# VectorE adds the gathered rows of all four tiles of a group in one instruction

### Which function is being tuned?

```python
z = jnp.concatenate([h[src], h[dst], edge_feat], axis=1)      # 100,000 x 266
g = jax.nn.sigmoid(z @ gate_w + gate_b)
c = jax.nn.softplus(z @ cand_w + cand_b)
m = g * c
agg = jax.ops.segment_sum(m, src, num_segments=h.shape[0])    # 6,250 x 128
...
agg_bn = (agg - mean) * jax.lax.rsqrt(var + BN_EPS) * bn_gamma + bn_beta
return jax.nn.softplus(h + agg_bn)
# and outside: x = _layernorm(x + layer(x))
```

### What was edited?

Before, VectorE adds the gathered rows of tiles 0 to 2 of a group (768 columns). For the fourth tile TensorE adds them in PSUM by a product with the identity matrix, and ScalarE copies the result from PSUM to SBUF. After, VectorE adds all four tiles (1024 columns) in one instruction, which waits for `z_done` and the gather; TensorE no longer waits for the gather; ScalarE's Abs waits for `z_added`.

```diff
@@ ScalarE
                     if live(base, u, 3):
-                        act.wait_ge(*((logs_ready, s * 3 + (n - 9)) if n else (last_z_copied, s - 2)))
+                        if n == 0:
+                            after(act, parts_ready, s - 4)
+                        act.wait_ge(*((logs_ready, s * 3 + (n - 9)) if n else (z_added, s - 2)))
                         nc.scalar.activation(to[:, b, :], source[:, b, :], function, **scaling).then_inc(logs_ready, 1)
...
-                if live(base, u, 3):
-                    after(act, parts_ready, s - 4)
-                    act.wait_ge(z_added, s - 2)
-                    nc.scalar.copy(z[:, b, LAST_Z], z_ps[:, b, LAST_Z]).then_inc(last_z_copied, 1)
@@ VectorE
                     dve.wait_ge(gathered[r], fills(base, u, 3, 16 * G))
-                    dve.wait_ge(z_full, s - 2)
+                    dve.wait_ge(z_done, s - 2)
                     after(dve, parts_ready, s - 4)
-                    v.tensor_tensor(z[:, b, 0:(G - 1) * D2], z_ps[:, b, 0:(G - 1) * D2],
-                                    dst_rows[:, r, 0:G - 1, :].rearrange("p j d -> p (j d)"), ALU.add).then_inc(z_added, 1)
+                    v.tensor_tensor(z[:, b, :], z_ps[:, b, :],
+                                    dst_rows[:, r, :, :].rearrange("p j d -> p (j d)"), ALU.add).then_inc(z_added, 1)
@@ TensorE
-                if live(base, u, 3):
-                    b, r = (u - 3) % 2, (u - 3) % RING
-                    pe.wait_ge(gathered[r], fills(base, u, 3, 16 * G))
-                    pe.matmul(z_ps[:, b, LAST_Z], ident[:, :], dst_rows[:, r, G - 1, :], start=False, stop=True).then_inc(z_full, 1)
...
                     after(pe, z_added, s - 3)
-                    after(pe, last_z_copied, s - 3)
...
-                                           stop=k == 2 and j < G - 1)
+                                           stop=k == 2)
                     mm.then_inc(z_done, 1)
```

More of the change, by code:

```diff
@@ L126, in gnn_kernel @@
         tile_block = sb("tile_block", [1, GROUPS, G])
-        LAST_Z = slice((G - 1) * D2, G * D2)
         BITS = (NB - 1).bit_length()
@@ L224, in gnn_kernel @@
         gathered = [sem(f"gathered{i}") for i in range(RING)]
-        (hot_ready, turned, hot_t_ready, z_done, z_full, last_z_copied, z_added, logs_ready, parts_ready, gate_ready,
+        (hot_ready, turned, hot_t_ready, z_done, z_added, logs_ready, parts_ready, gate_ready,
          message_ready, summed, agg_added) = mk(
-            "hot_ready", "turned", "hot_t_ready", "z_done", "z_full", "last_z_copied", "z_added", "logs_ready", "parts_ready",
+            "hot_ready", "turned", "hot_t_ready", "z_done", "z_added", "logs_ready", "parts_ready",
             "gate_ready", "message_ready", "summed", "agg_added")
```

### What did one profiled run look like?

How to read it: one execution, slowest core, us unless ns; L and a number is a source line. 1 busy time by engine, 2 the same in 40 slices (tenths; PEclk the granted TensorE clock), 3 DMA queues, 4 the chain that set the end, 5 groups by cost and what they waited for, 6 DMA issues and landing times.

```text
span 2458.8 us, 35666 instructions
## 1 busy us (share of the span) xinstructions
PE 1168.4 (48%) x7453; PEld 910.1 (37%) x7454; DVE 1223.5 (50%) x2633; ACT 1133.0 (46%) x2062; POOL 1676.0 (68%) x1710
## 2 busy tenths in 40 slices
PE   2004112333322333332247777777777777777660
PEld 1002001111111111111136666666666666666540
DVE  6999700000000000000037777777777777777678
ACT  1002000111111111111148888888888888888745
POOL 1002877777777777777777777777777777777735
PEclk9999999999999999999999999999999999999975
DMA  4101000000000000000023333433333333333541
GB/s 190 53 27 70 12 13 16 23 22 22 21 22 23 23 23 23 23 19 22 21 76 112 112 114 113 113 113 114 113 111 113 111 114 109 113 114 112 102 76 52
DMA packets 119438, 170.63 MB, mean 69 GB/s; under 512 B 31180, under 2 KB 89850, under 8 KB 118266
## 3 DMA queue, kind: packets, MB, share of 16 engines
q0 software_dynamic: 64960, 121.97, 18.8%
q1 hardware_dynamic: 52682, 34.54, 4.6%
q10 hardware_dynamic: 1776, 13.91, 1.3%
HBM read 134.16 MB, written 36.07 MB: 69 GB/s over the span
## 4 chain that ended last, share of the span: by engine, by line
POOL 57%; issue 26%; SPq 7%; DMA 3%; DVE 3%; PE 2%; ACT 0%; POOLq 0%; DVEq 0%; ACTq 0%
POOL records L426 30%; POOL ranking L434 27%; SPq L310 4%; SPq L311 3%; DMA x_in<-in_x_dram 1%; DMA ranking<-dst_table,rec 1%; DMA rec<-records 1%; DVE agg L858 0%; DVE hot L874 0%; DVE rstd L834 0%; SPq L309 0%; DVE agg L841 0%; DVE agg L870 0%; PE z_ps L908 0%; PE z_ps L907 0%
## 5 line engine op out<-in xcount | busy, mean ns | idle before, releaser
L434 POOL DMA_INDIRECT ranking<-dst_table,rec x832 | 838.8, 1008 | 258.4 <-issue 251.4
L426 POOL DMA_INDIRECT records<-stage,stage_row x782 | 764.9, 978 | 242.7 <-issue 238.2
L587 ACT ACTIVATE shared<-shared 128x1024 f32<-128x1024 f32 x624 | 668.8, 1072 | 0.2
L766 DVE TENSOR_TENSOR hot<-hot,src_parts 128x256 f32<-128x256 f32 x38 | 16.2, 425 | 761.7 <-ACT src_parts L552 761.7
L1017 PE MATMUL z_ps<-src_parts,ranking 128*128 x2496 | 390.2, 279 | 0.0
L791 DVE TENSOR_TENSOR shared<-z_ps,ranking 128x768 f32<-128x768 f32 x208 | 199.1, 957 | 262.8 <-PE z_ps L998 262.6
L998 PE MATMUL z_ps<-ranking,ident 128*128 128x256 f32 x416 | 145.8, 432 | 275.7 <-DMA ranking<-dst_table,rec 275.7
L1017 PEld LDWEIGHTS z_ps<-src_parts,ranking 128*128 128x128 bf16 x2496 | 250.3, 100 | 32.6 <-issue 0.2
L809 DVE SCALAR_TENSOR_TENSOR shared<-shared 128x1024 f32<-128x1024 f32 x208 | 253.7, 1220 | 0.2
L784 DVE TENSOR_TENSOR agg<-agg,sum_ps 128x128 f32 x832 | 232.9, 280 | 4.9 <-DVE agg L784 4.9
L1015 PE MATMUL z_ps<-w_stack,attr_t 128*128 128x256 bf16 x832 | 232.7, 280 | 0.0
(11 more groups left out here) (167 smaller groups left out, 1920.3 us busy)
## 6 DMA issues: line engine op xcount, KB each, us to landing
records<-hot ACTq DMA_DIRECT2D x8, 1664.0 KB, 13.4
rec<-records SPq DMA_DIRECT2D x208, 64.0 KB
ranking<-dst_table,rec POOLq DMA_INDIRECT x832
records<-stage,stage_row POOLq DMA_INDIRECT x782, 2.1
dst_table<-dst_out SPq DMA_DIRECT2D x49, 128.0 KB, 1.7
shared<-in_edge_attr_dram SPq DMA_DIRECT2D x1, 3879.5 KB
x_in<-in_x_dram SPq DMA_DIRECT2D x48, 64.0 KB, 1.9
out_dram<-agg SPq DMA_DIRECT2D x6, 448.0 KB
```

Of the source, the lines that this page charges most:

```text
L426: pool.indirect_dma_start(out=records, out_offset=bass.IndirectOffsetOnAxis(ap=stage_row[:, h, c:c + 1], axis=0), in_=stage[:, h, c, :], i ...
L434: pool.indirect_dma_start(out=dst_rows[:, r, j, :], out_offset=None, in_=dst_table, in_offset=bass.IndirectOffsetOnAxis(ap=rec[:, r, j, DS ...
L587: nc.scalar.activation(to[:, b, :], source[:, b, :], function, **scaling).then_inc(logs_ready, 1)
```

### How long did it take before?

| | before |
|---|---|
| median of 3 runs | 2456.18 us |
| span of the profiled execution | 2458.8 us |
| GpSimd busy | 1676.0 us (68%) |
| VectorE busy | 1223.5 us (50%) |
| TensorE busy | 1168.4 us (48%) |
| ScalarE busy | 1133.0 us (46%) |
| chain that ended last, by line | POOL L426 30%, POOL L434 27%; "issue" 26% in all |

### What happened to the run time?

Change in run time: +3.8%.

The kernel takes 2549.59 us after the change (median of 4 runs, 2547.56 to 2551.46) against 2456.09 us before (4 runs, 2455.22 to 2456.7). It is slower: the ratio is 1.038, 95% interval 1.0365 to 1.0395.

A forecast was written before the change was run, and what follows sets the result against it. GpSimd's gathers were taken to set the pace; stalls growing 0.76 us over 208 groups gave 158 us, cut by jitter to about 140 us, hence 2596 us, range 2435 to 2640.

The forecast's parts named there:

- GpSimd sets the pace, and the removed work is worth next to nothing: GpSimd's 832 gathers bound the kernel; the removed identity product and ScalarE's copy were worth about 1 us, at the last group.
- VectorE's maximum moves 0.51 us forward: In each group the addition ends 0.51 us sooner, moving the maximum from 0.36 us after a gather's start to about 0.1 before.
- a held gather ends some 0.82 us after VectorE's instruction: A gather begun during VectorE's maximum seems to wait for its end, then need 0.82 us more; one such took 1.91 us.
- the 1.07 us of the usual fourth gather: In the usual group before the change, the maximum starts 0.36 us after the gather, which takes only 1.07 us.
- the present loss: Mean gather stall before the change: 0.24 us a group, from 1008 against 948 ns, four times.
- the 140 us: Predicted added time from gather stalls: 0.76 x 208 = 158 us, about 140 us after jitter spares some groups.
- jitter of the landings: Variation in when gathered rows land, claimed to spare some groups the stall, taking 158 us to about 140 us.
- the phase stays: A stalled gather also lands later, so VectorE keeps its place against GpSimd; mean stall about 1.0 us a group.
- open to the stall until 0.13 us after its start: A gather loses up to 1 us if VectorE's maximum is running about 0.13 us after the gather's start.
- The strongest way to the other side: VectorE starts some 0.2 us later, the maximum falls behind the sensitive moment, stalls vanish: 35 us saved, 2421 us.
- the extra waits: VectorE's added waits after the change, which could make its start some 0.2 us later than the forecast took it.
- the rivals: Follow-up explanations: VectorE's longer addition costs the time (A); gathers wait for records, or TensorE's lower clock does it (B).

### Why was the prediction right in its direction and mechanism, and one term too large?

**The main cause.** The kernel became 93.5 us slower (2549.59 against 2456.09 us) because VectorE's line 806, a maximum and addition of 1024 columns with both operands in SBUF, now runs when GpSimd starts the fourth gather of a group (each of the 208 groups has four, and GpSimd's gathers set the pace). A gather held by it took 1.89 us in the mean instead of 0.95. 142 of 832 gathers were over 1.5 us after the change, 10 before. The sum of all stalls (durations beyond 0.945 us) went from 53.4 to 140.6 us, and the gathers with the idle time between them grew by 87.9 us where the span of the profiled execution grew by 87.0. The runs show it: with a copy of 128 columns that nobody uses (0.28 us) put ahead of that instruction on VectorE, the changed kernel took 2423.83 us, 126 us less than without the copy and 1.5% less than the kernel before; with that instruction cut to 128 columns, and so the rest of its result left out, it took 2419.27 us.

**That GpSimd sets the pace, and the removed work is worth next to nothing.** Right. The identity product and ScalarE's copy are gone, ScalarE is busy 59 us less, and none of it shows in the time: the gathers alone account for the whole growth of the span. With the addition cut to three of the four tiles as well (0.27 us less in each group, the fourth tile's rows left out), the kernel took 2557.08 us, no less than with it.

**That VectorE's maximum moves 0.51 us forward, from 0.36 us behind the start of the fourth gather to about 0.1 us ahead of it.** Right, though 0.36 less 0.51 is 0.15 us ahead by the forecast's own numbers. The median over the 208 groups went from 0.38 us behind to 0.10 us ahead, a move of 0.48 us. The addition begins when the rows land and takes 1224 ns (1.22 us forecast).

**That a held gather ends some 0.82 us after VectorE's instruction.** Right: 0.81 to 0.84 us in all 151 cases after the change in which line 806 held a gather. The Trainium skill, page "SBUF — State Buffer", section "Who interferes with whom", says that a VectorE instruction with two SBUF inputs contends with a GpSimd instruction that reads SBUF. The same page of the Trainium skill, section "Summary: rules for kernel authors", says that the second of the two to issue is blocked until the first finishes. For the gathers the trace agrees: one started 0.09 us after the maximum waits (1.94 us), one started 0.16 us ahead of it doesn't (0.95 us with one more copy), and one started during the addition, which has one operand in PSUM, takes 0.95 us (205 of them after the change). For VectorE it doesn't: with one more copy 190 of the 208 maxima begin while a gather runs, and they take 1.22 us (1.25 at most), as they do alone.

**What held the gathers before the change.** The forecast set the 1.07 us of the usual fourth gather beside the maximum that begins 0.36 us behind it, and named no other instruction. In fact the comparison, which also has two SBUF operands, held it: the gather ended 0.82 us after the comparison. A maximum that begins after a gather costs that gather nothing. The sum wasn't hurt, as it took 0.24 us a group as the present loss, wherever it came from.

**The term that was mis-sized: how many groups stall, and so the 140 us.** The forecast took about 1.0 us of stall for every group, less 0.24 us of present loss, 158 us in all, and let jitter of the landings spare enough groups to make 140. Measured: 87 us of added stalls, 0.68 us a group in all instead of about 1.0. A held gather was sized well, at 0.94 us. The step that failed is that the phase stays: it stays for six groups and then goes for two. Of the first six of each eight groups 139 of 156 fourth gathers were held, of the last two 1 of 52. Jitter isn't what spares those two. In them VectorE's addition starts 0.20 or 0.21 us after the rows land (14 landings in the chain that ended last) instead of 0.02 or 0.03 us (3 landings at the other places), because, by that chain, VectorE's sequencer passes its waits for `z_done` and `parts_ready` only after the landing. So the maximum is 0.2 us later too, and the gather is the first to start. By an estimate from these rows, the 52 groups at 0.94 us each are 49 us, nearly the whole gap between 140 and 87.

The forecast also took a gather to be open to the stall until 0.13 us after its start, where the moment that counts is the start itself. After the change there were 47 fourth gathers for which the maximum began between 0.02 us ahead and 0.13 us behind, and none took over 0.95 us; with one more copy there were 122, and none took over 0.96 us. Where it began 0.04 us ahead or earlier, every one was held.

**The strongest way to the other side.** The forecast said that if VectorE came some 0.2 us later, the maximum would fall just behind the sensitive moment and the time would be 2421 us. In the changed kernel that is just what happens, by the extra waits that the forecast named, but in two groups of eight only. When one copy made every group later by about 0.2 us, the time was 2423.83 us. The sum behind that alternative was sound.

**What the rivals left.** TensorE's granted clock fell from 0.99 to 0.91 in the stage, but the addition waited 284.4 of its 293.3 us for the gathers and 7.9 us for TensorE, so the clock isn't in the chain. Why VectorE's waits come after the landing in just two groups of eight wasn't tried. Eight groups are one pass of its loop, but no run shows that the loop is the cause.

### What carries over to other kernels?

Where GpSimd issues indirect DMAs back to back and sets the pace, ask of every VectorE instruction with two SBUF operands whether it is running when a gather starts: here that costs the gather most of the rest of that instruction, up to 1.06 us more on 0.95. A change that takes work off the other engines moves their phase, and its price is read by laying the new start times over the gathers in the timeline, not from busy shares. Do this for a whole pass of the loop, as two of eight groups behaved unlike the others here. A delay of 0.2 us in the right place was worth 126 us, and the shortened instruction 130 us. To tie such an instruction to a gather's start by a semaphore, or to split it, would aim at the same; neither was tried here.

### What did the runs show of the hardware that was not expected?

- The start decides, not the overlap: a gather that started 0.16 us ahead of a 1.22 us instruction with two SBUF operands took 0.95 us beside it, and one that started 0.09 us behind it took 1.94 us. The edge is sharp: after the change all 139 fourth gathers for which the maximum began 0.9 to 0.04 us earlier were held, and none of the 47 for which it began at most 0.02 us earlier, or up to 0.13 us later.
- It goes one way only: the maximum took 1.22 us whether a gather had started before it or not.
- The last part of VectorE's instruction costs nothing. A held gather ends 0.82 us after the instruction and a free one 0.95 us after its own start, so a start in the instruction's last 0.13 us or so loses no time (with one more copy, a gather started 0.05 us before the comparison ended and took 0.95 us).
- Less work on VectorE made the kernel no faster (2557.08 us with three tiles added instead of four), and more work made it faster (2423.83 us with 208 copies more).
- The comparison with two SBUF operands holds a gather in the same way as the maximum: with two more copies it ended at 1824.79 and the gather at 1825.61, 0.82 us later.
